# Second phase of a two-part kernel: the down product from two parts, probabilities divided before they are turned, weights formed in the streams

## The edit

It replaces four things, all in the second phase.

1. The product with w2 is made from two parts of w2 and of the hidden features, chunk by chunk as the chunks arrive, for both output halves. ScalarE rounds the upper part of a chunk, GpSimd subtracts it for the lower part, and the short last chunk holds both parts on its 128 rows, so it takes two products for each half and the other five take three.
2. The probabilities are divided on GpSimd, half a tile at a time, before they are turned. Widening, turning and copying of the rates are gone, and the output of the attention product is only copied.
3. The weights function between the phases is gone. Each engine loads and cuts weights inside its own stream during the first passes, in buffers that are not in use yet; the second layer's parts go to DRAM from there. Short vectors are kept once for each layer.
4. ORDER and the banks are a new list, and the step names change with the work.

```diff
-STEPS = {... 2: "resload score mask exp rate rx rt rtc pt att onorm",
-         3: "wo add mean cen sq sqs var dev xn hn hns ga gelu gated wd fin store sum turn turnc x1load outstore"}
+STEPS = {... 2: "resload score mask exp rate pn pt att onorm",
+         3: "wo add mean cen sq sqs var dev xn hn hns ga gelu gated hh hl wd fin store sum turn turnc x1load outstore"}
...
-            def project_down(s, slot, layer, m):
-                psum.wait_free(pe, s, f"wd{m}")
-                if m == 0:
-                    pe.wait_ge(w_2_loaded, 16 * 2 * (layer + 1))
-                for k in range(HID_CHUNKS):
-                    pe.wait_ge(h2_done.sem, h2_done.at(s, k + 1))
-                    last = nc.tensor.matmul(psum.tile(f"wd{m}")[:], w_2[:, k, m * P:(m + 1) * P], h2[:, k, :], start=(k == 0), stop=(k == HID_CHUNKS - 1))
-                psum.filled(last, f"wd{m}")
+            def project_down(s, slot, layer, k):
...
+                if k < HID // P:
+                    pe.wait_ge(h2_lower_done.sem, h2_lower_done.at(s, k + 1))
+                else:
+                    pe.wait_ge(h2_tail_done.sem, h2_tail_done.at(s, 1))
+                upper, lower, held = w_2[0], w_2[1], k % H_SLOTS
+                parts = [(upper, h2_upper), (lower, h2_upper)] + ([(upper, h2_lower)] if k < HID // P else [])
+                for m in range(CHUNKS):
+                    for n, (weights, x) in enumerate(parts):
+                        last = nc.tensor.matmul(psum.tile(f"wd{m}")[:], weights[:, k, m * P:(m + 1) * P].bitcast(F32R),
+                                                x[:, held, :].bitcast(F32R), start=(k == 0 and n == 0),
+                                                stop=(k == HID_CHUNKS - 1 and n == len(parts) - 1))
...
+            def upper_hidden(s, slot, layer, m):
+                rows = hid_rows(m)
+                act.wait_ge(h2_done.sem, h2_done.at(s, m + 1))
...
+                nc.scalar.activation(h2_upper[0:rows, m % H_SLOTS, :].bitcast(F32R), h2[0:rows, m % 2, :], ACT.Copy)\
+                    .then_inc(h2_upper_done.sem, 1)
...
+            def lower_hidden(s, slot, layer, m):
+                if m < HID // P:
+                    held = m % H_SLOTS
+                    pool.wait_ge(h2_upper_done.sem, h2_upper_done.at(s, m + 1))
+                    nc.gpsimd.tensor_tensor(h2_lower[:, held, :].bitcast(F32R), h2[:, m % 2, :], h2_upper[:, held, :], ALU.subtract)\
+                        .then_inc(h2_lower_done.sem, 1)
...
+            def lower_tail(s, slot, layer, m):
+                if m == HID // P:
+                    rows, held = hid_rows(m), m % H_SLOTS
+                    dve.wait_ge(h2_upper_done.sem, h2_upper_done.at(s, m + 1))
+                    nc.vector.tensor_tensor(h2_upper[LOWER_TAIL_AT:LOWER_TAIL_AT + rows, held, :].bitcast(F32R), h2[0:rows, m % 2, :],
+                                            h2_upper[0:rows, held, :], ALU.subtract).then_inc(h2_tail_done.sem, 1)
...
-            def widen_rate(s, slot, layer, w):
...
-                nc.gpsimd.tensor_tensor(rate_wide[:], row_rate[:, w, :].unsqueeze(2).to_broadcast([P, HEADS, DIM_HEAD]),
-                                        one[:].unsqueeze(2).to_broadcast([P, HEADS, DIM_HEAD]), ALU.mult)\
-                    .then_inc(rate_wide_done.sem, 1)
+            def normalise_probs(s, slot, layer, w, half):
+                lo, hi = keys_of(w)
+                at = slice(4 * half, 4 * half + 4)
                 pool.wait_ge(row_rate_done.sem, row_rate_done.at(s, w + 1))
+                probs = scores[w % 2][:, at, lo:hi]
+                nc.gpsimd.tensor_tensor(probs, probs, row_rate[:, w, at].unsqueeze(2).to_broadcast([P, 4, hi - lo]), ALU.mult)\
+                    .then_inc(normal_done.sem, 1)
...
             def turn_probs(s, slot, layer, w, i):
...
-                pe.wait_ge(probs_done.sem, probs_done.at(s, PAIRS * w + blocks[-1][0] // 2 + 1))
+                pe.wait_ge(normal_done.sem, normal_done.at(s, 2 * w + blocks[-1][0] // 4 + 1))
...
-            def turn_rate(s, slot, layer, w):
...
-            def copy_rate(s, slot, layer, w):
...
-                nc.vector.tensor_tensor(o_t[:, :, w * WINDOW:(w + 1) * WINDOW],
-                                        psum.tile(f"o{w}")[:].rearrange("p (n c) -> p n c", c=WINDOW), rate_t[:], ALU.mult)\
+                nc.vector.tensor_copy(o_t[:, :, w * WINDOW:(w + 1) * WINDOW], psum.tile(f"o{w}")[:].rearrange("p (n c) -> p n c", c=WINDOW))\
                     .then_inc(o_t_done.sem, 1)
...
-        load_stack_weights(nc, inp, squares, rotary, ln_g, ln_b, b_1a, b_1g, b_2, w_qkv, w_1, parts_dram)
...
+            for i, loaded in enumerate(qkv_loaded):
+                at = slice(i * INNER, (i + 1) * INNER)
+                act.wait_ge(loaded, 16)
+                nc.scalar.activation(w_qkv[0][:, :, at].bitcast(F32R), qkv_whole[i], ACT.Copy).then_inc(upper_done, 1)
...
+                if s == 0 and w in (1, 2):
+                    pool.wait_ge(upper_done, len(qkv_loaded) + w)
+                    nc.gpsimd.tensor_tensor(w_1[1][:, w - 1, :].bitcast(F32R), w_1_whole[w - 1], w_1[0][:, w - 1, :], ALU.subtract)\
+                        .then_inc(pool_cut, 1)
...
```

More of the change, by code:

```diff
@@ L41 @@
 G_TAIL_AT = 64
+H_SLOTS = 3
+LOWER_TAIL_AT = 64
 W_1_COLS = (2 * (HID // P) + 1) * P
@@ L912, in stack_pass @@
         w_1 = [sb(f"w_1{i}", [P, CHUNKS, W_1_COLS]) for i in range(2)]
[L913 to L921, removed]
-        load_stack_weights(nc, inp, squares, rotary, ln_g, ln_b, b_1a, b_1g, b_2, w_qkv, w_1, parts_dram)
+        w_2 = [sb(f"w_2{i}", [P, HID_CHUNKS, DIM]) for i in range(2)]
+        rotary = sb("rotary", [P, TILES, 2, 2, DIM_HEAD])
+        ln_g = sb("ln_g", [P, DEPTH, CHUNKS])
+        ln_b = sb("ln_b", [P, DEPTH, CHUNKS])
+        b_1a = sb("b_1a", [P, DEPTH, HID_CHUNKS])
+        b_1g = sb("b_1g", [P, DEPTH, HID_CHUNKS])
+        b_2 = sb("b_2", [P, DEPTH, CHUNKS])
         eps_bias = sb("eps_bias", [P, 1])
-        one = sb("one", [P, 1])
         norm_bias = sb("norm_bias", [P, 1])
@@ L1044, in stack_pass, with spare_moved, loads_of, wait_spare @@
         w_o_loaded, w_1_loaded, w_2_loaded = sem("w_o_loaded"), sem("w_1_loaded"), sem("w_2_loaded")
+        upper_done, qkv_cut, pool_cut = sem("upper_done"), sem("qkv_cut"), sem("pool_cut")
+        tables_loaded, rotary_done, vectors_loaded = sem("tables_loaded"), sem("rotary_done"), sem("vectors_loaded")
+        rotary_moved = sem("rotary_moved")
+        early, late = range(0, 3), range(3, len(spare))
+        moved = [sem("early_moved"), sem("late_moved")]
+        def spare_moved(n):
+            return moved[n in late]
+        def loads_of(jobs):
+            return 16 * sum(len(spare[n][1]) for n in jobs)
+        def wait_spare(eng, s, *jobs):
+            if s == 0:
+                for done, group in zip(moved, (early, late)):
+                    if any(n in group for n in jobs):
+                        eng.wait_ge(done, 3 * loads_of(group))
         def probs_t_signal(w, i):
@@ L1114, in stack_pass, with _ @@
         with nc.Block() as block:
+            @block.sync
+            def _(sp):
+                for i, done in enumerate(qkv_loaded):
+                    at = slice(i * INNER, (i + 1) * INNER)
+                    sp.dma_start(qkv_whole[i], inp["L0_ffn_wqkv"][0].rearrange("(c p) f -> p c f", p=P)[:, :, at]).then_inc(done, 16)
+                sp.dma_start(squares[:], inp["c_squares"].rearrange("p (s c) -> p s c", c=P)).then_inc(tables_loaded, 16)
+            @block.scalar
+            def _(act):
+                half = DIM_HEAD // 2
+                act.dma_start(tables, inp["c_rotary"]).then_inc(tables_loaded, 16)
+                for i, name in enumerate(("L0_ffn_q_scale", "L0_ffn_k_scale")):
+                    rows = inp[name].unsqueeze(0)
+                    act.dma_start(scales[:, :, 0, i, :], rows.to_broadcast([P, DEPTH, DIM_HEAD])).then_inc(tables_loaded, 16)
+                    act.dma_start(scales[:, :, 1, i, 0:half], rows[:, :, half:].to_broadcast([P, DEPTH, half])).then_inc(tables_loaded, 16)
+                    act.dma_start(scales[:, :, 1, i, half:], rows[:, :, 0:half].to_broadcast([P, DEPTH, half])).then_inc(tables_loaded, 16)
             @block.vector
@@ L1122, in _ @@
                 nc.vector.memset(row_sum[:], 0.0)
[L1123 to L1127, removed]
+                nc.vector.memset(w_2_whole[:, whole, :], 0.0)
+                for c in range(CHUNKS):
+                    nc.vector.memset(w_1_whole[c][:, 2 * whole * P:], 0.0)
+            @block.gpsimd
+            def _(pool):
+                for signal in signals:
+                    pool.sem_inc(signal.sem, 1)
         block = ctx.enter_context(nc.Block())
@@ new lines, in load_first @@
+            def load_first():
+                for c in range(CHUNKS):
+                    for to, at, cols in folds:
+                        sp.dma_start(w_1_whole[c][:, to:to + cols], inp["L0_ffn_w1"][0, c * P:(c + 1) * P, at:at + cols])\
```

(103 more changed lines are left out.)

270 lines of the change are left out of this document (128 added, 142 removed).

## The computation

```python
def _layer(x, wqkv, qs, ksc, wo, lg, lb, w1, b1, w2, b2):
    h = shift_token(x)
    q, k, v = jnp.split(h @ wqkv, 3, axis=-1)      # 8 heads of 64
    ...
    q, k = rotary_xpos(l2norm(q) * qs, l2norm(k) * ksc)
    o = local_attention(q, k, v)                   # windows of 128, each looks at itself and the one before
    x = x + o @ wo
    h = shift_token(x)
    h = layernorm(h) * lg + lb
    h = h @ w1 + b1                                # 256 -> 2 * 682
    a, g = jnp.split(h, 2, axis=-1)
    h = a * jax.nn.gelu(g, approximate=False)
    return x + h @ w2 + b2                         # 682 -> 256
```

## Baseline

| what | value |
|---|---|
| median of 3 runs | 4597.49 us (4596.18 to 4599.5) |
| the profiled execution's own time | 4595.64 us |
| its span in the trace | 4593.9 us |
| granted TensorE clock, mean of the span | 0.977 of full speed |
| TensorE (PE) busy over the span | 4205.7 us, 92% |
| VectorE (DVE) | 3699.9 us, 81% |
| ScalarE (ACT) | 2733.2 us, 59% |
| GpSimd (POOL) | 2161.0 us, 47% |
| PE busy, 2200 to 3000 us | 778.86 us of 800 |
| chain that ended last, its largest pieces | PE L1321 12.86 us, PE L1332 10.31 us |

### Its profile

The page is one execution under the profiler, slowest core; times in us unless marked ns, Lnnn a source line. Parts: engine busy times, 40 slices in busy tenths (PEclk is TensorE's granted clock), DMA queues, the critical chain, the costliest instruction groups (busy, mean ns, idle before and its releaser), DMA issues. The chain is left out here.

```text
span 4593.9 us, 60638 instructions
## 1 busy us (share of the span) xinstructions
PE 4205.7 (92%) x19806; PEld 2613.9 (57%) x19806; DVE 3699.9 (81%) x6070; ACT 2733.2 (59%) x5844; POOL 2161.0 (47%) x1028
## 2 busy tenths in 40 slices
PE   4999999999999998379999999999999999999997
PEld 3444444444444443157676666767667676666765
DVE  3999999999999999477777777777777777777763
ACT  4777767777776774046565555646556565555653
POOL 1999999999999999121111111111111111111110
PEclk7999999999999999689999999999999999999999
DMA  2333333333333332300000000001100101000010
GB/s 74 104 115 115 113 118 115 116 116 120 115 120 120 125 110 106 138 15 15 28 15 28 15 15 28 15 28 42 61 22 23 34 19 38 19 29 28 19 33 24
DMA packets 110264, 290.99 MB, mean 63 GB/s; under 512 B 18684, under 2 KB 38752, under 8 KB 109184
## 3 DMA queue, kind: packets, MB, share of 16 engines
q1 hardware_dynamic: 101936, 275.07, 17.5%
q10 hardware_dynamic: 8016, 12.03, 0.7%
HBM read 246.42 MB, written 40.63 MB: 62 GB/s over the span
## 5 line engine op out<-in xcount | busy, mean ns | idle before, releaser
L838 POOL TENSOR_TENSOR a_state<-a_state,a_c_wide 128x1024 f32<-128x1024 f32 x512 | 1196.5, 2372 | 31.7 <-DVE a_state L778 30.6
L562 PE MATMUL a_y_sum<-a_state,a_ident 128*128 128x512 f32 x2048 | 942.9, 597 | 2.5 <-POOL a_state L838 2.5
L1444 POOL TENSOR_TENSOR b_by_cos<-b_qk,b_rotary 128x1024 f32<-128x1024 f32 x128 | 306.8, 2397 | 1165.3 <-DVE b_qk L1486 1165.3
L778 DVE TENSOR_TENSOR_SCAN a_state<-a_decay,a_slot 128x1024 f32<-128x1024 f32 x352 | 791.0, 2274 | 3.1
L1208 PE MATMUL b_bank<-b_w_qkv,b_hx_part 128*128 128x512 f32 x2304 | 637.2, 415 | 112.8 <-DVE b_hx_part L1463 64.0
L1450 POOL TENSOR_TENSOR b_rate_wide<-b_row_rate,b_one 128x512 f32<-128x512 f32 x128 | 133.2, 1041 | 1065.8 <-DVE b_row_rate L1542 1058.1
L562 PEld LDWEIGHTS a_y_sum<-a_state,a_ident 128*128 128x128 f32 x2048 | 385.5, 191 | 405.2 <-issue 339.1
L1379 ACT ACTIVATE b_scores<-b_scores,b_row_bias 128x256 f32<-128x256 f32 (+1 forms) x1024 | 477.7, 469 | 155.0 <-DVE b_row_bias L1532 155.0
L1321 PE MATMUL b_bank<-b_hn_part,b_w 128*128 128x512 f32 x2112 | 526.3, 402 | 28.9 <-ACT b_gelu L1425 22.1
L1208 PEld LDWEIGHTS b_bank<-b_w_qkv,b_hx_part 128*128 128x128 f32 x2304 | 417.4, 191 | 234.7 <-DVE b_hx_part L1463 72.8
L700 ACT ACTIVATE a_decay<-a_dt,a_neg_a 128x512 f32<-128x512 f32 x704 | 458.8, 712 | 108.8 <-DVE a_state L778 106.5
(11 more groups left out here) (208 smaller groups left out, 6961.2 us busy)
## 6 DMA issues: line engine op xcount, KB each, us to landing
a_c_wide<-bc_rows SPq DMA_DIRECT2D x256, 512.0 KB, 3.6
a_b_wide<-bc_rows SPq DMA_DIRECT2D x80, 512.0 KB, 4.6
b_hx<-stack_rows SPq DMA_DIRECT2D x64, 256.0 KB, 4.0
b_x_res<-stack_rows SPq DMA_DIRECT2D x32, 512.0 KB, 4.5
a_xt<-in_L_attn_x SPq DMA_DIRECT2D x16, 512.0 KB, 6.0
x_rows<-a_x_t SPq DMA_DIRECT2D x16, 512.0 KB, 5.3
stack_rows<-a_h_t SPq DMA_DIRECT2D x16, 512.0 KB, 5.3
stack_rows<-b_xc SPq DMA_DIRECT2D x16, 512.0 KB, 2.9
```

What stands on the lines that cost most here:

```text
L562: last = nc.tensor.matmul(y_sum[dd][:], ident[:], state[state_ring.slot[q]][:, i, :], start=False, stop=(j == GROUPS - 1 and i == GROUP - 1))
L778: nc.vector.tensor_tensor_scan(flat(h), flat(factor), flat(term), 0.0, ALU.mult, ALU.add).then_inc(scan_done.sem, 1)
L838: nc.gpsimd.tensor_tensor(h[:], h[:], c_wide[c_ring.slot[q // 2]][:], ALU.mult).then_inc(cmul_done.sem, 1)
L1444: nc.gpsimd.tensor_tensor(by_head(by_cos), by_head(qk), for_heads(rotary[layer][:, w, 0], DIM_HEAD), ALU.mult)\
```

## Expected

The prediction took TensorE to bound the second phase, 778.86 of 800 us busy. Its terms, 144 + 42 - 10 + 5 - 22 = 159 us saved, gave 4438 us, range 4400 to 4490.

## Timing with the edit

New time over old: 0.9758, so faster.

| | before | after |
|---|---|---|
| median of the timed runs beside each other | 4598.49 us | 4487.13 us |
| ratio, 95% interval | | 0.9758 (0.9743 to 0.9772) |
| the profiled execution's span | 4593.9 us | 4485.4 us |
| first projection on TensorE | 1925.6 us | 1889.4 us |
| first score product | 1981.7 us | 1975.7 us |

The kernel became faster by 111 us of 4598. The lower rows of the table are the starts of these groups' instructions in the two traces, and they say where the time went: between the first and the last output projection, 31 passes, 2501.7 us became 2390.2, so 111.5 us or 3.6 us a pass. TensorE started its first projection 36.2 us earlier, but by the first output projection it was 4.1 us late. The last part gained 1.1.

What follows compares the result with a forecast made beforehand.

Steps and rivals of the forecast that it cites:

- The turns of the rates: Second phase, TensorE: the 16 turns a pass, at 0.157 us each, go, saving 2.5 us a pass.
- The w2 product: Second phase, TensorE: 24 f32 records, 10.5 us a pass, become 34 single-pass matmuls, 8.5 us, saving 2.0 us a pass.
- What is given back in each pass: Second phase: division between exponentials and turns, and hidden chunks passing ScalarE and GpSimd, cost 0.7 us a pass, 22 us.
- The steady stretch in sum: The second phase's passes: 144 us saved over 32 passes less 22 given back, 122 us.
- The stretch between the phases and the first passes: TensorE's 62.2 us idle before its first projection falls to 20, 42 saved, less about 10 for loads and cuts.
- The end: The kernel's end, where the last w2 product stood alone in the chain with 10.31 us, gains some 5 us.
- the strongest rival: Second phase: exposed waits for divisions cost 8.4 us a pass against 4.5 saved, giving 4685 us; slower by over 0.2%: 0.04.

## Afterwards

### Why the prediction was right or wrong

The direction was right, and the main cause of the measured outcome is the one forecast: in the second phase TensorE's own time sets the pace, and the change takes work from it. From the first to the last output projection, 31 passes, TensorE's busy time fell by 131.9 us and the stretch by 111.5. Work that is put back costs nearly its own time again. With TensorE's 16 turns of the rates a pass put back alone, waited for by no other engine, the kernel after took 4563.75 us instead of 4487.13. With the w2 product as a plain f32 product alone it took 4560.14. With both it took 4635.97, 39.6 us above the kernel before (4596.37 beside it). So these two savings are all of the gain. Some 20 of the 39.6 us come from the f32 product that was put back, which was spread over chunks and so cost 20.2 us more than the old one; the other half is what the rest of the change costs, 17.8 us of it idle time of TensorE in the 31 passes.

The forecast was 4438 us and the time 4487.13, near the upper end of its range. Point by point:

- **The turns of the rates** were put at 2.5 us a pass, 80 us. Put back, they cost 76.6. Right.
- **The w2 product** was put at 10.5 us a pass as plain f32 against 8.5 in parts, 64 us. The old form was read rightly: its 768 records took 334.9 us, 10.5 us a pass. The new one was put too low, because its price was borrowed from the product with w1, 0.249 us a record; its own 1088 took 285.9 us, 0.263 each and 8.9 us a pass. So TensorE's time for it fell by 49 us and not by 64.
- **What is given back in each pass** was put at 0.7 us, 22 us, because of the division and of the chunks' way over ScalarE and GpSimd. The size came out: TensorE's idle time in the 31 passes grew by 20.4 us. For the division the reason was wrong, so that the size fits is luck in part: with the division cut down to one key of each half tile the kernel took 4491.05 us, no less. For the chunks' way no run stands alone, but none of TensorE's waits from 2600 to 3400 us is for it. The waits that TensorE now has in each pass are for VectorE; the longest is the product for the mean, 1.4 us a pass, at a bank that VectorE has to empty.
- **The steady stretch in sum** was forecast as 122 us and measured as 111.5 from the first to the last output projection. Nearly right, and the price of the w2 product in parts is what is short.
- **The stretch between the phases and the first passes** was put at 42 saved, less 10. This is the term that was mis-sized: it came to a loss of 4 us instead of a saving of 32, and that is 36 of the some 50 us that the forecast missed in the traces. The saving came, 36.2 us earlier at the first projection. The giving back was 40.3 us instead of 10: 12.0 us in the four tiles of pass 0 (67.3 against 55.3 us from the first projection to the last turn, with VectorE's four additions of the rotated halves 9.4 us longer), 18.2 us more in one wait of TensorE ahead of the first score (19.0 against 0.8), and 10.1 us more from there to the first output projection (70.4 against 60.3), where TensorE waited 15.6 us for such additions of the next pass instead of 0.3.
- **The end** was put at 5 us and gave 1.1.

The runs show what stands behind the giving back. The wait of 19.0 us was for a copy by ScalarE that stood behind a cut, which waited 18.8 us for a load of w2, which the DMA queue issued only after stores that were not ready. With the load issued first the wait was gone, yet the kernel took 4479.87 us, 7.3 less, since the masking then waited 6.4 us for the store out of the borrowed score buffers. With GpSimd's subtractions of weights cut short as well it took 4460.4 us, and TensorE waited 25.0 us for the additions of the rotated halves in passes 0 and 1 instead of 38.2. In the kernel after, these additions had run beside GpSimd's long steps for the weights and the rotary table and had taken 3582 ns on average instead of 1226 in the four tiles of pass 0. The forecast allowed 10 us for these loads and cuts without looking at which step each would meet; the dear parts were their place in the queue and what they did to VectorE. Not shown is how much of the 40.3 us the remaining differences of the first passes cost, such as the new list itself.

The slower kernel that was named as the strongest rival, with TensorE waiting 8.4 us a pass for divisions, did not come: in 2600 to 3400 us none of TensorE's waits is for a division, and leaving nearly all of the division out gained nothing.

### What to carry to other kernels

Where one engine is busy 97% of a stretch, price a change by what it takes from that engine, and expect nearly all of it back. Take the price of an instruction from a product that lies in the stream as the new one will: the plain f32 product cost 0.436 us a record in one stretch and 0.463 in chunks, and a price borrowed from another product was 6% too low here. When an old form is put back to price it, check that it costs what it cost before. Work that is moved from a gap between phases into the streams is free only if the first passes have room on every engine that it touches: look at which engine's steps in the chain of the first pass run at the same time as the moved work, and at the order in which one queue issues loads and stores that wait for different things. A load that an engine waits for belongs ahead of stores for which nobody waits yet; where the stores leave a borrowed buffer, their place in the queue is the next thing to look at.

### What the runs showed of the hardware

- An addition on VectorE with two SBUF inputs of 128x1024 took 1.23 us alone and 3.2 to 4.0 us beside a GpSimd step of 2.8 to 3.6 us with inputs in SBUF, and in the case shown ended 1.1 us, about its own length, after the end of GpSimd's subtraction. In the steady stretch of the kernel after this addition took 1.22 us, but the products with the sine table, which start together with GpSimd's product with the cosine table, took from 0.68 to 2.6 us.
- One plain f32 product of 128x512, two records, cost 0.87 us with a pass's 12 in one stretch and 0.93 us spread over chunks; a single-pass one cost 0.264 us. With the parts made and waited for in both kernels, the 34 single-pass products in place of 12 plain ones made the kernel 73.0 us faster over 32 passes.
- TensorE's added work was additive to within 1 us of 149, at 96.4% busy: idle time of 2.8 us a pass took up almost none of it.
